# Three key and query products per tile, contiguous one-hot tables, a filled start, and scatters by piece

### Which function is being tuned?

```python
h = softmax_pool(x, w)                                  # 64 x 62 x 192
# attention on layernorm(h)
qkv = (hn @ w_qkv + b_qkv); q = q * 16 ** -0.5
attn = einsum('bhnd,bhmd->bhnm', q, k)
attn = softmax(einsum('bhnm,hg->bgnm', attn, w_l) + b_l)
attn = einsum('bhnm,hg->bgnm', attn, w_w) + b_w
h = h + (attn @ v) @ w_proj + b_proj
# mixture on layernorm(h)
scores = sigmoid(x @ gate_weight.T)
topk_score, topk_ids = top_k(scores.T, 496)             # per expert
xg = x[topk_ids]
out = (silu(xg @ Wg) * (xg @ Wu)) @ Wd * topk_score
y = zeros.at[topk_ids].add(out)
h = h + y + (silu(x @ Ws_g.T) * (x @ Ws_u.T)) @ Ws_d.T
```

### What was edited?

The columns of the key and query weights are put in another order, so that three products of 128 rows take the place of four of 96; the contraction of the scores is cut at 128 and 64 in place of 96 and 96, and the scaled query is copied by two ACT instructions in place of one. The one-hot tables are laid out by tile, so that the histogram's operands are contiguous, and the tables of owners are made with fewer GpSimd steps. The first row load is waited for in two parts; ACT computes a tanh, and TensorE six filler products, in the fill of the pipeline. The first two gathers read the row numbers straight from `idx_all`, the first expert's weights are split earlier, the load of the second expert's weights waits for the first gather, and the scatter of the last expert but one goes out by piece, as that of the last did.

```diff
-        ps_qk = bank[4][0:HC, 0:4 * TT].rearrange("p (a n) -> p a n", a=4)
+        ps_qk = bank[4][0:MAIN, 0:3 * TT].rearrange("p (a n) -> p a n", a=3)
...
-        hot_hi = sb("hot_hi", [TT, EXPERTS, HI, TILES], BF16, hot)
-        hot_lo = sb("hot_lo", [TT, EXPERTS, LO, TILES], BF16, hot)
+        hot_hi = sb("hot_hi", [TT, SETS, TILES, HI, SE], BF16, hot)
+        hot_lo = sb("hot_lo", [TT, SETS, TILES, LO, SE], BF16, hot)
...
-        qT = [sb(f"qT{p}", [HC + 1, KC, TT], scope=att) for p in range(2)]
-        kT = [sb(f"kT{p}", [HC, TT], scope=att) for p in range(2)]
-        ks = [sb(f"ks{p}", [HC + 1, KC, HEADS, TT], scope=att) for p in range(2)]
+        qT = [sb(f"qT{p}", [MAIN, 2, TT], scope=att) for p in range(2)]
+        kT = [sb(f"kT{p}", [REM, TT], scope=att) for p in range(2)]
+        ks = [sb(f"ks{p}", [MAIN, 2, HEADS, TT], scope=att) for p in range(2)]
...
-                sp.dma_start(xT_in[p][:], xT[t]).then_inc(x_loaded[p], 16)
-                sp.dma_start(xp_in[p][:], xp[t]).then_inc(x_loaded[p], 16)
+                sp.dma_start(xT_in[p][:], xT[t]).then_inc(xT_loaded[p], 16)
+                if t == 0:
+                    sp.dma_start(w_tok_sb[:], w_tok.rearrange(halves, k=KC)).then_inc(tok_loaded, 16)
+                sp.dma_start(xp_in[p][:], xp[t]).then_inc(xp_loaded[p], 16)
 
             halves = "(k p) n -> p k n"
             load_x(0, 0)
-            sp.dma_start(w_tok_sb[:], w_tok.rearrange(halves, k=KC)).then_inc(tok_loaded, 16)
...
@@ -471,6 +473,7 @@
                 apart(sp)
                 load_down(e)
 
+            sp.wait_ge(gathered[0], 64)
             next_in(1)
             for g in range(IDS_GROUP, GROUPS):
                 store_base(g, g % 2)
...
-                if n < 3:
-                    ins = pool.memset((own, in_part, up_to)[n][:], 1.0)
-                elif n == 3:
-                    ins = pool.memset(here[:], 0.0)
+                if n < 2:
+                    ins = pool.memset((up_to, here)[n][:], 0.0)
                 else:
-                    table, steps, last = ((own[:], [[LO, SE]], LO - 1),
-                                          (in_part[:], [[LO, SE], [GROUP, PARTS]], GROUP - 1),
-                                          (up_to[:], [[LO, SE], [GROUP, PARTS], [1, GROUP]], 0))[n // 2 - 2]
-                    if n % 2 == 0:
-                        steps = [[-step, size] for step, size in steps[:2]] + [[0, size] for step, size in steps[2:]]
-                        ins = pool.affine_select(out=table, in_=table, compare_op=ALU.is_ge, fill=0.0, base=0,
-                                                 pattern=steps, channel_multiplier=1)
-                    else:
-                        ins = pool.affine_select(out=table, in_=table, compare_op=ALU.is_ge, fill=0.0, base=last,
-                                                 pattern=steps, channel_multiplier=-1)
+                    r = n - 2
+                    ins = pool.affine_select(out=up_to[:, :, :, r:], in_=up_to[:, :, :, r:], compare_op=ALU.not_equal,
+                                             fill=1.0, base=-r * SE, channel_multiplier=1,
+                                             pattern=[[-1, SE], [-GROUP * SE, PARTS], [0, GROUP - r]])
...
-                    pool.tensor_tensor(ks[p][0:HC, 1], kT[p][:].unsqueeze(1).to_broadcast([HC, HEADS, TT]),
-                                       mix_in[:, 1, :].unsqueeze(2).to_broadcast([HC, HEADS, TT]),
+                    pool.tensor_tensor(ks[p][0:REM, 1], kT[p][:].unsqueeze(1).to_broadcast([REM, HEADS, TT]),
+                                       mix_in[0:REM, 1, :].unsqueeze(2).to_broadcast([REM, HEADS, TT]),
...
+            def first_gather(e):
+
+                for j in range(GROUP):
+                    pool.indirect_dma_start(out=xg[e][:, j, :], out_offset=None, in_=rows_dram,
+                                            in_offset=bass.IndirectOffsetOnAxis(
+                                                ap=idx_all[:, e, j:j + 1].bitcast(U32), axis=0)
+                                            ).then_inc(gathered[e], 16)
...
             pool.wait_ge(idx_ready, 1)
-            gather(0, 0)
-            gather(1, 1)
+            apart(pool)
+            first_gather(0)
+            first_gather(1)
...
             turn(EXPERTS - 2, 0)
-            scatter(EXPERTS - 2, 0)
+            scatter(EXPERTS - 2, 0, by_piece=True)
             scatter(EXPERTS - 1, 1, by_piece=True)
...
             act.wait_ge(const_pool, CONSTS)
             act.wait_ge(const_dve, 11)
+            nc.scalar.activation(first_tanh[:], minus_half[:], ACT.Tanh)
...
-                    nc.scalar.copy(kT[p][:], ps_qk[:, 3, :]).then_inc(k_ready, 1)
+                    nc.scalar.copy(kT[p][:], ps_qk[REM:MAIN, 2, :]).then_inc(k_ready, 1)
                     count_ge(act, s_mm, 2 * upto(t, -2))
-                    nc.scalar.mul(qT[p][0:HC], ps_qk[:, 0:2, :], float(HD) ** -0.5).then_inc(q_ready, 1)
+                    nc.scalar.mul(qT[p][:, 0], ps_qk[:, 0, :], float(HD) ** -0.5)
+                    nc.scalar.mul(qT[p][0:REM, 1], ps_qk[0:REM, 2, :], float(HD) ** -0.5).then_inc(q_ready, 1)
...
             act.wait_ge(sh_base, GROUPS)
             x_high(0, 0)
-            split_down(0, 0)
+            split_high(1, 1, 0)
+            split_high(1, 1, 1)
 
             act.wait_ge(sh_base, 2 * GROUPS)
             act.wait_ge(sh_act, FC_SH * GROUPS)
             act.wait_ge(sh_y_mm, 2 * GROUPS)
-            expert(0, 0)
+            split_down(0, 0)
+            expert(0, 0, first=True)
             expert(1, 1)
...
-                dve.tensor_tensor(ks[p][0:HC, 0], ps_qk[:, 2, :].unsqueeze(1).to_broadcast([HC, HEADS, TT]),
-                                  mix_in[:, 0, :].unsqueeze(2).to_broadcast([HC, HEADS, TT]),
+                dve.tensor_tensor(ks[p][:, 0], ps_qk[:, 1, :].unsqueeze(1).to_broadcast([MAIN, HEADS, TT]),
+                                  mix_in[:, 0, :].unsqueeze(2).to_broadcast([MAIN, HEADS, TT]),
                                   ALU.mult).then_inc(ks0_ready, 1)
...
             def one_hot(k):
 
                 for l in range(2 * k, 2 * k + 2):
-                    dve.tensor_scalar(hot_lo[:, :, l, :], pos_lo[:].rearrange("p (e t) -> p e t", e=EXPERTS),
+                    dve.tensor_scalar(hot_lo[:, :, :, l, :],
+                                      pos_lo[:].rearrange("p (s t e) -> p s t e", s=SETS, e=SE),
                                       float(l), None, ALU.is_equal)
                 for h in range(4 * k, min(4 * k + 4, HI)):
-                    ins = dve.tensor_scalar(hot_hi[:, :, h, :], pos_hi[:].rearrange("p (e t) -> p e t", e=EXPERTS),
+                    ins = dve.tensor_scalar(hot_hi[:, :, :, h, :],
+                                            pos_hi[:].rearrange("p (s t e) -> p s t e", s=SETS, e=SE),
                                             float(h), None, ALU.is_equal)
                 ins.then_inc(hot_ready, 1)
...
-            counts = ps_x[0][:, 0:EXPERTS * HI].rearrange("p (s e h) -> p s e h", s=SETS, h=HI)
-            dve.tensor_tensor(owned[:], counts, own[:].unsqueeze(1).unsqueeze(3).to_broadcast([128, SETS, SE, HI]),
+            counts = ps_x[0][:, 0:EXPERTS * HI].rearrange("p (s h e) -> p s h e", s=SETS, h=HI)
+            dve.wait_ge(owned_seq, 1)
+            dve.tensor_tensor(owned[:], counts, own[:].unsqueeze(1).unsqueeze(1).to_broadcast([128, SETS, HI, SE]),
...
             def first_weights(k):
                 if k == 0:
+                    split_low(0, 0, 0)
+                    split_low(0, 0, 1)
                     dve.wait_ge(idx_mm, 1)
                     dve.tensor_copy(idx_all[:].rearrange("p e j -> p (e j)"),
                                     ps_x[1][0:SLOTS, 0:EXPERTS * GROUP]).then_inc(idx_ready, 1)
-                if k % 2 == 1:
-                    split_low(0, 0, k // 2)
+                if k in (1, 3):
+                    split_low(0, 0, 2 + k // 2)
 
             def nothing(k):
                 pass
 
             shared_group(IDS_GROUP, first_weights)
-            x_low(0, 0)
             free_base(7, 1)
             shared_out(7, 1, 0)
+            x_low(0, 0)
             shared_out(7, 1, 1)
...
+            def busy(times):
+
+                for _ in range(times):
+                    nc.tensor.matmul(bank[3].rearrange("p (a n) -> p a n", a=4), ident[:],
+                                     ident[:].unsqueeze(1).to_broadcast([128, 4, 128]), start=True, stop=True)
...
-                        (qT[p][0:HC + 1, 0, rows], ks[p][0:HC + 1, 0, g0:g0 + HALF, keys]),
-                        (qT[p][0:HC, 1, rows], ks[p][0:HC, 1, g0:g0 + HALF, keys])])
+                        (qT[p][:, 0, rows], ks[p][:, 0, g0:g0 + HALF, keys]),
+                        (qT[p][0:REM + 1, 1, rows], ks[p][0:REM + 1, 1, g0:g0 + HALF, keys])])
...
-                    for a in range(4):
-                        cols = slice(a * HC, (a + 1) * HC)
+                    for a in range(3):
```

(69 more changed lines are left out.)

7 lines of the change are left out of this document (3 added, 4 removed).

### What does the profiler show before the change?

How to read it: one execution, slowest core, us unless ns; L and a number is a source line. 1 busy time by engine, 2 the same in 40 slices (tenths; PEclk the granted TensorE clock), 3 DMA queues, 4 the chain that set the end, 5 groups by cost and what they waited for, 6 DMA issues and landing times.

```text
span 932.5 us, 16407 instructions
## 1 busy us (share of the span) xinstructions
PE 875.8 (94%) x5092; PEld 660.2 (71%) x5092; DVE 651.4 (70%) x1376; ACT 422.9 (45%) x1226; POOL 477.0 (51%) x395
## 2 busy tenths in 40 slices
PE   3899999999999999798999999899999999999993
PEld 3466767777667666455656366788888899888883
DVE  2578887788888888726767024878887788887861
ACT  1346666666666666521111013455555555455530
POOL 3456666666666667600000023277776777667744
PEclk9899999999999999999999659899999999999996
DMA  3431111111111110000010006466666655566522
GB/s 83 112 84 44 47 44 44 44 44 43 44 43 45 43 44 27 11 12 25 21 29 25 9 10 153 112 133 166 148 142 151 138 134 134 133 128 151 110 21 26
DMA packets 71696, 68.87 MB, mean 74 GB/s; under 512 B 35342, under 2 KB 59663, under 8 KB 71632
## 3 DMA queue, kind: packets, MB, share of 16 engines
q1 hardware_dynamic: 30466, 55.08, 21.3%
q0 software_dynamic: 40960, 12.99, 9.9%
q10 hardware_dynamic: 206, 0.01, 0.0%
HBM read 55.08 MB, written 12.44 MB: 72 GB/s over the span
## 4 chain that ended last, share of the span: by engine, by line
PE 74%; DVE 10%; issue 5%; POOL 4%; DMA 3%; ACT 2%; POOLq 1%; SPq 0%; DVEq 0%; ACTq 0%
PE bank L1253 52%; PE bank L1554 7%; DVE ks L851 4%; PE bank L1556 3%; PE bank L1495 3%; DVE prob L927 2%; PE bank L1399 2%; DMA raw_in<-in_w_rem 1%; PE bank L1377 1%; PE bank L1507 1%; PE bank L1307 1%; PE bank L1391 1%; DVE ssum L921 1%; POOL out_h L618 1%; PE bank L1386 1%
## 5 line engine op out<-in xcount | busy, mean ns | idle before, releaser
L618 POOL DMA_INDIRECT out_h<-base,idx_s x64 | 143.3, 2240 | 81.9 <-DVE base L1182 45.0
L783 ACT ACTIVATE silu<-bank 128x496 f32<-128x496 f32 x96 | 56.0, 585 | 133.5 <-PE bank L1253 133.2
L1554 PE MATMUL bank<-w_down,act_hi 128*124 128x384 f32 x384 | 111.5, 360 | 2.2 <-DVE act_lo L1197 2.2
L1190 DVE TENSOR_TENSOR act_sh<-silu,bank 128x496 f32<-128x496 f32 x96 | 64.2, 670 | 61.8 <-PE bank L1253 52.3
L599 POOL DMA_INDIRECT xg<-rows_scratch,idx_g x64 | 84.8, 1325 | 32.2 <-issue 28.8
L1253 PE MATMUL bank<-ks,qT 97*64 97x372 f32 (+3 forms) x512 | 99.5, 510 | 1.2 <-POOL ks L570 0.7
L1556 PE MATMUL bank<-w_down,act_lo 128*124 128x192 f32 x384 | 97.1, 253 | 0.0
L592 POOL COPY idx_g<-idx_all 124x4 int32 (+1 forms) x16 | 16.0, 999 | 150.1 <-DVE idx_all L1148 136.5
L570 POOL TENSOR_TENSOR ks<-kT,mix_in 96x1488 f32<-96x1488 f32 x32 | 85.6, 2674 | 0.5 <-ACT kT L688 0.5
L1253 PE MATMUL bank<-x_hi,w_hi 128*128 128x496 f32 x192 | 76.6, 399 | 4.3 <-DVE act_sh L1190 4.3
L851 DVE TENSOR_TENSOR ks<-bank,mix_in 96x1488 f32<-96x1488 f32 x32 | 54.5, 1704 | 35.8 <-ACT qT L690 35.8
(11 more groups left out here) (171 smaller groups left out, 1917.8 us busy)
## 6 DMA issues: line engine op xcount, KB each, us to landing
raw_in<-in_w_main SPq DMA_DIRECT2D x16, 768.0 KB, 5.5
raw_in<-in_w_rem SPq DMA_DIRECT2D x32, 384.0 KB, 7.3
raw_down<-in_wd SPq DMA_DIRECT2D x16, 576.0 KB, 4.9
xT_in<-in_xT SPq DMA_DIRECT2D x32, 186.0 KB
xp_in<-in_xp SPq DMA_DIRECT2D x32, 186.0 KB
rows_scratch<-row SPq DMA_DIRECT2D x32, 100.8 KB
out_h<-base SPq DMA_DIRECT2D x8, 372.0 KB
xg<-rows_scratch,idx_g POOLq DMA_INDIRECT x64, 4.1
```

The costliest lines, as they stand in the source:

```text
L618: pool.indirect_dma_start(out=out_rows, out_offset=bass.IndirectOffsetOnAxis(ap=idx_s[p][:, j:j + 1].bitcast(U32), axis=0), in_=yo[p][:, j ...
L783: nc.scalar.activation(silu[f % 2][:], ps_g[f % 2][:, 0:CAP], ACT.Silu).then_inc(silu_ready, 1)
L1190: dve.tensor_tensor(act_full[f % 2], silu[f % 2][:], ps_u[f % 2][:, 0:CAP], ALU.mult).then_inc(act_ready, 1)
L1554: nc.tensor.matmul(ps_y[j % 2][0:SLOTS, 0:2 * C], act_hi[p][:, f, slots], w_down[p][:, f].rearrange("p a c -> p (a c)"), start=(f == 0), s ...
```

### How long did it take before?

| | |
|---|---|
| median of 3 runs | 934.42 us (933.37 to 935.08) |
| profiled execution | 934.28 us, span 932.5 us |
| TensorE matmul busy | 875.8 us (94%) |
| VectorE busy | 651.4 us (70%) |
| ScalarE busy | 422.9 us (45%) |
| GpSimd busy | 477.0 us (51%) |

### Did it help?

New time over old: 0.969, so faster.

The changed kernel took 903.51 us (median of 4 runs, 902.0 to 910.35), the kernel before beside it 933.89 us. The ratio is 0.969, with a 95% interval of 0.9636 to 0.9743, so 30.4 us less. The profiled execution took 904.95 us, span 903.1 us.

What follows compares the result with a forecast made beforehand. The prediction took TensorE as the histogram's limit and the chain through the key and query products as attention's. Gains of 18 + 7 + 2.5 + 3.5 + 4.5 = 35.5 us, less 3, gave 902 us, 8 times in 10 between 892 and 913.

Steps and rivals of the forecast that it cites:

- the 64 matmuls falling to the pace of their weight loads: Histogram: with contiguous tables the 64 matmuls take 148 ns each, 9.5 us instead of 27.8, about 18 us less.
- The experts' start: Before expert 1: its 13.58 us weight load starts earlier, removing about 3.5 of TensorE's 4.3 us of idle time.
- Attention: Attention loop: net 0.22 us less per tile, times 32 tiles, 7 us less.
- The net gain a tile: Attention loop: four products fewer save 0.55 us; wider stationary tiles cost 0.1, a second query copy 0.2; net 0.22 us.
- The fill: Pipeline start: the first tanh's 1.28 us table load leaves the chain, fillers may gain as much again; 2.5 us.
- The end: Last expert's scatter: sent by piece, it starts about 5 us earlier, worth 4.5 us.
- The feared price: DVE before the histogram: 47 one-hot writes in runs of 8 might take twice as long, 13.4 us more.
- 3 taken off for the one-hot writes: Deduction from the summed gain: 3 us for the chance that DVE's one-hot writes slow down.

### Why was the prediction right?

902 us was predicted, within 892 to 913, and 903.5 us measured. The total is right, but not term by term.

**The main cause is the histogram's strided operands.** The prediction put 18 us on the 64 matmuls falling to the pace of their weight loads. They fell below it: from 0.43 to 0.106 us apart, 27.0 to 6.7 us in all, which is 20.3 us. That pace of the weight loads was the wrong bound: with only the weights' table strided a load took 0.146 us, and the products still started 0.105 us apart at full clock. So the 20.3 us come from the moved operand, whose elements lay 64 bytes apart (it was not tried strided beside contiguous weights). The contiguous tables alone, in the kernel before, made the kernel 23.7 us faster, ratio 0.9761 (0.973 to 0.9792), of the whole change's 30.4. It was the reading and not the array that set the pace: in the kernel before it was the same at both levels of the clock (stretch, length, PE busy and instructions, then the other engines, clock, DMA share, GB/s):

```profile
514.50:519.00 4.50, 4.50 (x12) 1.51 (x11) 0.67 (x1) 0.00 (x0) 0.00 (x0) 0.99 0.04 15
519.50:541.00 21.50, 21.50 (x52) 7.44 (x51) 0.00 (x0) 0.00 (x0) 0.00 (x0) 0.50 0.00 0
```

12 in 4.5 us at 2.4 GHz, 52 in 21.5 us at 1.2 GHz; an instruction of 0.61 us shows in each window that it touches, so both are 0.43 us apart. The Trainium skill has the rule in "SBUF — State Buffer", section "Door 1: The DMA port swizzle", in the note on SBUF "cachelines": an SBUF line is 16 bytes, at least two accesses in a row must hit one line for full speed, and a stride of up to 8 bf16 elements is free. By that rule a stride of 32 elements pays on every one; the trace agrees, with four times the time per product.

**A follow-on gain that the prediction had not seen.** In the kernel before, TensorE stood at half clock from 519.1 us, in the slow histogram, to 556.5 us, in the last shared group. With the tables alone the half clock lasted 10.2 us, and the way from the last histogram start to the first down product fell from 55.6 to 50.1 us.

**The experts' start: expected 3.5 us less, and measured 0.5 us less, with most of the follow-on gain given back.** The step that failed: the load of the second expert's weights was to start some microseconds earlier and so to remove 3.5 of TensorE's 4.3 us of idle time. I counted the earlier split of the buffer and left out the new wait of SyncE on the first gather and the place of the splits on ACT. TensorE idled 9.6 us there instead of 4.3, and the way from the last histogram start to the first down product took 55.1 us. In the two variants with the same order there (without fillers, and with GpSimd waiting for both loads at once) it took 54.6 and 52.6 us; in the old order, behind a fast histogram, 50.1 and 51.1. So the new order costs between 1.5 and 5 us. Without SyncE's wait the way took 51.5 us and the kernel 898.9 us, although the load then shared the DMA engines with the gathers and took 17.5 us from issue to landing instead of 12.0. So the wait buys less than it costs, by 1 to 4 us. The reordering as a whole was not tried apart from the rest.

**Attention: expected 7 us.** The net gain a tile was about right: 0.22 us predicted, and 11.36 became 11.09 us on the chain, as the sum of 0.35 us from the products (0.55 predicted), 0.11 from the transposes, and 0.18 lost by the second query copy. From the third tile's transposes to the last's it is 6.6 us less (335.5 to 328.9). Two things were left out. Up to the third tile, mostly at the slow clock, the new products cost time: alone in the kernel before, 1.0 us. And the prediction had the chain run through TensorE, ACT and DVE alone, where the scores also wait for the keys on GpSimd: with the three products alone, the scores started at the limit behind these keys in 18 of 31 tiles, a tile took 11.24 us on the mean of 23, and the kernel won only 1.8 us, ratio 0.998 (0.996 to 1.0). The load wait in two parts, which the prediction gave no price in the loop, takes part of that away: with GpSimd waiting for both loads at once a tile of the changed kernel took 11.15 us, with the split wait 11.09. The rest stays open. In the profiled execution of the changed kernel attention won only 3.3 us behind the first tile, for one DVE instruction of 3.42 us; in the two variants with the same loop (without SyncE's wait, and without the fillers) 6.0 and 5.7 us.

**The fill: expected 2.5 us, measured 2.6 us at the first tile, but not by the fillers.** Without the six filler products the first transposes start at 35.7 us, with them at 35.6, and the kernel took 900.0 us (0.9596 to 0.9673), which the interval doesn't tell from 903.5. In both, TensorE's products were at the slow level until about 51 us (with the fillers, but for 6 to 13 us). The products and the tables have no part in the 2.6 us: with either alone the first transposes start at 38.2 us as before. What remains is the row load waited for in two parts, with the pooling weights sent earlier (GpSimd's first subtraction starts at 3.69 us for 8.85), and the first tanh's table load of 1.28 us at 3.14 us, off the chain. They weren't told apart.

**The end: expected 4.5 us, measured 1.5 us.** From the last down product to the end of the span it is 12.2 us, before 13.7. The mechanism was right: the scatter before the last was out of the way at 884.6 us. What the prediction left out is that the last scatter is then held by its own data, ready at 888.2 us, and that its four pieces still take 2.5 us each. In the three variants of the changed kernel the end took 11.4 to 12.6 us, in the three with the old end 13.7 to 15.2, so 1 to 4 us less.

**The feared price didn't come.** The one-hot writes in runs of 8 elements took 0.287 us, before 0.285. Writes of this size doubled only where the read was strided: with the positions read 16 bytes apart one took 0.618 us.

By the milestones of the profiled executions the 29.4 us are 20.3 of the histogram, 3.3 of attention, 2.6 of the fill, 0.5 of the experts' start with the follow-on gain in it, 1.5 of the end, and 1.2 of the stretches between, where the prediction had 18, 7, 2.5, 3.5 and 4.5, less 3 taken off for the one-hot writes. A main term that was too small, a follow-on gain that nobody had counted, and the 3 us that weren't needed covered terms that were too large. That the total came within 2 us is in good part luck.

### What carries over to other kernels?

Lay the moved operand of a matmul out so that its columns are contiguous, and let a producer with slack pay for the order; a product whose pace doesn't change when the clock falls to half is waiting for its operand, not for the array. When a load is put behind another transfer to keep it out of the way, look at what stands in order behind the load on every engine: here a wait that spared the gather put the splits on ACT later in front of its first activations, and cost 1 to 4 us. And price a removed instruction by the chain that it stood in after the change, with what the new form adds, and look for the next engine that comes close: the products' 0.55 us a tile were 0.27 at best, and 0.09 (2.6 us in the 29 tiles behind the third) as long as GpSimd's keys came late. Last, look at the clock before a mean is read as a pace: 64 starts 0.133 us apart were 0.105 at one level and 0.207 at the other.

### What did the runs show of the hardware that was not expected?

- A bf16 product of 248 columns, with the moved operand 64 bytes apart, takes 0.43 us at both levels of the clock; contiguous it takes 0.106 us. A strided weight load of 128 columns takes 0.146 us, contiguous 0.098 us, and that alone slows nothing here: between such loads the products started 0.105 us apart at full clock and 0.207 at half.
- DVE comparing 512 uint16 elements into bf16: 0.287 us whether it writes in runs of 32 or of 8 elements, 0.618 us when it reads them 16 bytes apart. In "Advanced Engine Details and Errata", section VectorE Performance Modes, the Trainium skill asks for unit stride and a 16-bit type for its packed mode; the trace agrees as far as the read goes, and here the runs of 8 on the write side cost nothing.
- The profile's granted clock starts with its first record. In the kernel with the tables alone that record comes at about 51 us and the rows before it read 1.00, yet the first tile's transposes took 0.418 us there and 0.271 us later. In the kernel before it comes at about 34 us, so the 1.00 from 0 to 30 us in its table is no measurement: its two transposes at 16 us took 0.65 us, where the changed kernel's took 0.42 at full clock. Early in a span the products' own durations are the better witness.
- The fillers did raise the clock: the first pooling product took 0.81 us instead of 1.61, and the granted clock from 6 to 12.5 us was 1.00. But from about 13 us on, with TensorE waiting again, it was at half in spite of them until about 50 us.
